# Another order of the engines' work in the third stage of a four-layer kernel: first normalisation on VectorE, the feed-forward's transposes and the routing places moved up

### Which function is being tuned?

```python
x = x + _L0_gnn_ref(_layernorm(x), adj, ...)      # graph convolutions
x = x + _L0_ffn_ref(_layernorm(x), ...)           # recurrence over the nodes
x = x + _L1_gnn_ref(_layernorm(x), adj, adj, ...)
x = x + _L1_ffn_ref(_layernorm(x), ...)

def _L1_gnn_ref(x, ...):
    xp = jnp.einsum('mn,bnf->bmf', L_norm, x)
    h = relu(_layernorm(xp @ Wc + bc, g1, be1))
    x1 = h + x
    q, k, v = x1 @ Wq, x1 @ Wk, x1 @ Wv                      # 4 heads of 32
    attn = softmax(where(adjacency > 0, q k^T / sqrt(hd), -1e9))
    x2 = _layernorm(x1 + (attn v) @ Wo + bo, g2, be2)
    m = gelu(x2 @ W1 + b1) @ W2 + b2
    return _layernorm(x2 + m, g3, be3)

def _L1_ffn_ref(x, ...):
    shared = gelu(x @ W1s + b1s) @ W2s + b2s
    rw = softmax(x @ Wr)                                     # 8 experts, top 2
    routed = sum of the two chosen experts' feed-forwards, weighted
    return shared + routed
```

### Which lines change?

All of it is in the third stage, and every group passes the same operations. On TensorE the routing places and the transposes of x2n (own feed-forward) move ahead of the last two shared feed-forward products. On ScalarE the normalisation to x2n moves ahead of the second shared activation, and the copy of its transposes ahead of the third; the first normalisation (`c_xn`) leaves ScalarE. On VectorE `c_xn` comes between the choice of experts and their places; the sum `c_x1t` moves from the end of a round into the next round, behind `c_res2`; `c4_gained` and `c_x3` move ahead of `c_h` and of the reciprocal `c_inv`; the statistics for the last normalisation move ahead of `c_ot`; and the last normalisation `c_x4n` moves ahead of the sum `e_y`. GpSimd no longer computes the shift for `c_xn`, and takes the fifth deviation before the last three row writes instead of after them; the second comes after five instead of six.

```diff
@@ semaphore tables: the steps in their new order, c_xn under ca_dve, c1_neg_mean and c1_shift gone
...
@@ GpSimd
                 if exists(s0, n0):
-                    inverse_deviation(0, s0, n0, with_shift=True)
+                    inverse_deviation(0, s0, n0)
...
                 if exists(s3, n3):
-                    scatter(s3, 3, 6)
+                    scatter(s3, 3, 5)
                 if exists(s0, n0):
                     inverse_deviation(1, s0, n0)
-                if exists(s3, n3):
-                    scatter(s3, 6, 8)
                 if exists(s2, n2):
                     inverse_deviation(4, s2, n2)
+                if exists(s3, n3):
+                    scatter(s3, 5, 8)
@@ VectorE
                     V.tensor_tensor(squares(block_mid), squares(psum[:, 7, :]), row("bo"), ALU.add).then_inc(marks("c_res2"), 1)
+                if g1:
+                    dve.wait_ge(*done("c_relu", s1, n1))
+                    dve.wait_ge(*done("c_xnt_psum", s1, n1))
+                    V.tensor_tensor(block_in, block_in, psum[:, 5, :], ALU.add).then_inc(marks("c_x1t"), 1)
...
                     choose(s3, n3)
+                if g0:
+                    dve.wait_ge(*done("c1_rstd", s0, n0))
+                    if g1:
+                        dve.wait_ge(*done("c_xnt_psum", s1, n1))
+                    normalize(0, squares(kept_x(s0)), squares(normed_x), "c_xn")
+                if g3:
                     place(s3, n3)
...
                     group_moments(3, "c4_moments")
+                if g2:
+                    (c4_gained, then c_x3, as below)
                 if g0:
                     dve.wait_ge(*done("c_h_psum", s0, n0))
                     V.tensor_tensor(squares(conv_out), squares(psum[:, 7, :]), row("bc"), ALU.add).then_inc(marks("c_h"), 1)
...
                     V.reciprocal(sums_inv[:], sums[:]).then_inc(marks("c_inv"), 1)
-                if g2:
-                    dve.wait_ge(*done("c4_moments", s2, n2))
                 if g0:
                     dve.wait_ge(*done("c2_stats", s0, n0))
-                if g2:
-                    for b in range(WIDE):
-                        last = V.scalar_tensor_tensor(squares(block_ff)[:, b, :], squares(block_ff)[:, b, :], moments[:, 3, b, 0:1],
-                                                      row("g3")[:, 0, :], ALU.subtract, ALU.mult)
-                    last.then_inc(marks("c4_gained"), 1)
...
                     group_moments(1, "c2_moments")
-                if g2:
-                    dve.wait_ge(*done("c4_gained", s2, n2))
-                    dve.wait_ge(*done("c4_rstd", s2, n2))
-                    dve.wait_ge(*done("c_x_be3", s2, n2))
-                    dve.wait_ge(sem("out_stored", s2), 16 * n2 - 15)
-                    for b in range(WIDE):
-                        last = V.scalar_tensor_tensor(squares(kept_y(s2))[:, b, :], squares(block_ff)[:, b, :], rstd[:, 3, b:b + 1],
-                                                      squares(kept_x(s2))[:, b, :], ALU.mult, ALU.add)
-                    last.then_inc(marks("c_x3"), 1)
-                if g1:
-                    (c_ot)
                 if g2:
                     dve.wait_ge(*done("c_x3", s2, n2))
                     group_stats(4, squares(kept_y(s2)), "c5_stats")
...
                     group_moments(4, "c5_moments")
+                if g1:
+                    (c_ot)
                 if g0:
                     dve.wait_ge(*done("c2_rstd", s0, n0))
                     normalize(1, squares(conv_out), squares(conv_out), "c_hn")
-                if g3:
-                    (e_y)
                 if g2:
...
                     normalize(4, squares(kept_y(s2)), routed[:, s2 % SLOTS, :, 0:P], "c_x4n")
-                if g0:
-                    (c_x1t)
+                if g3:
+                    (e_y)
@@ ScalarE
                 shared_up(0)
+                if g2:
+                    normalized(2, s2, n2, squares(block_mid), squares(block_mid), "c_x2n")
                 shared_up(1)
                 copied("c_q", queries, 7)
                 copied("c_k", keys, 4)
-                if g2:
-                    normalized(2, s2, n2, squares(block_mid), squares(block_mid), "c_x2n")
                 copied("c_v", values, 5)
-                shared_up(2)
-                shared_up(3)
                 if g2:
                     act.wait_ge(*done("c_x2t_psum", s2, n2))
                     A.activation(mid_columns, psum[:, 6, :], ACT.Identity, bias=column("be2"), scale=column("g2")).then_inc(marks("c_x2t"), 1)
+                shared_up(2)
+                shared_up(3)
...
-                if g0:
-                    if g1:
-                        act.wait_ge(*done("c_xnt_psum", s1, n1))
-                    normalized(0, s0, n0, squares(kept_x(s0)), squares(normed_x), "c_xn")
                 for h in range(HEADS - 1):
                     exps(h)
@@ TensorE
                 if g3:
-                    shared_up(2)
-                    if g0:
-                        pe.wait_ge(*done("c_x2", s0, n0))
-                    shared_up(3)
+                    (routing places: wait for d_chosen, five small products)
                 if g2:
                     pe.wait_ge(*done("c_x2n", s2, n2))
...
                     transposes(psum[:, 6, :], squares(block_mid), marks("c_x2t_psum"))
+                if g3:
+                    shared_up(2)
+                    if g0:
+                        pe.wait_ge(*done("c_x2", s0, n0))
+                    shared_up(3)
                 if g2:
                     pe.wait_ge(*done("c_x2t", s2, n2))
                     (products c_up0, c_up1)
-                if g3:
-                    (routing places)
```

More of the change, by code:

```diff
@@ L105, in build @@
             "cc_psum": ("c_x2t_psum", "c_up0_psum", "c_up1_psum", "c_ff_psum", "c_x4t_psum", "d_logits_psum"),
-            "cd_psum": ("e_up0_psum", "e_up1_psum", "e_up2_psum", "e_up3_psum", "d_places_psum", "e_down_psum"),
-            "ca_act": ("c_hs", "c_xn", "c_xp"),
+            "cd_psum": ("e_up0_psum", "e_up1_psum", "d_places_psum", "e_up2_psum", "e_up3_psum", "e_down_psum"),
+            "ca_act": ("c_hs", "c_xp"),
             "cb_act": ("c_relu", "c_q", "c_k", "c_v", "c_exp0", "c_exp1", "c_exp2", "c_exp3", "c_pt0", "c_pt1", "c_pt2", "c_pt3", "c_inv_wide"),
@@ L116, in build @@
                        "d_slot0", "d_slot1", "d_slots", "d_den", "d_inv", "d_w", "e_y"),
-            "ca_pool": ("c1_var", "c1_neg_mean", "c1_rstd", "c1_shift", "c2_var", "c2_rstd"),
+            "ca_pool": ("c1_var", "c1_rstd", "c2_var", "c2_rstd"),
             "cb_pool": ("c_x_be3",),
@@ L918, in one_round @@
                     group_moments(3, "c4_moments")
+                if g2:
+                    dve.wait_ge(*done("c4_moments", s2, n2))
+                    for b in range(WIDE):
+                        last = V.scalar_tensor_tensor(squares(block_ff)[:, b, :], squares(block_ff)[:, b, :], moments[:, 3, b, 0:1],
+                                                      row("g3")[:, 0, :], ALU.subtract, ALU.mult)
+                    last.then_inc(marks("c4_gained"), 1)
+                    dve.wait_ge(*done("c4_gained", s2, n2))
+                    dve.wait_ge(*done("c4_rstd", s2, n2))
+                    dve.wait_ge(*done("c_x_be3", s2, n2))
+                    dve.wait_ge(sem("out_stored", s2), 16 * n2 - 15)
+                    for b in range(WIDE):
+                        last = V.scalar_tensor_tensor(squares(kept_y(s2))[:, b, :], squares(block_ff)[:, b, :], rstd[:, 3, b:b + 1],
+                                                      squares(kept_x(s2))[:, b, :], ALU.mult, ALU.add)
+                    last.then_inc(marks("c_x3"), 1)
                 if g0:
@@ L926, in one_round @@
                     V.reciprocal(sums_inv[:], sums[:]).then_inc(marks("c_inv"), 1)
-                if g2:
-                    dve.wait_ge(*done("c4_moments", s2, n2))
                 if g0:
                     dve.wait_ge(*done("c2_stats", s0, n0))
-                if g2:
-                    for b in range(WIDE):
-                        last = V.scalar_tensor_tensor(squares(block_ff)[:, b, :], squares(block_ff)[:, b, :], moments[:, 3, b, 0:1],
-                                                      row("g3")[:, 0, :], ALU.subtract, ALU.mult)
-                    last.then_inc(marks("c4_gained"), 1)
-                if g0:
-                    if not g2:
-                        carry_wait(5)
-                    group_moments(1, "c2_moments")
-                if g2:
-                    dve.wait_ge(*done("c4_gained", s2, n2))
-                    dve.wait_ge(*done("c4_rstd", s2, n2))
-                    dve.wait_ge(*done("c_x_be3", s2, n2))
-                    dve.wait_ge(sem("out_stored", s2), 16 * n2 - 15)
-                    for b in range(WIDE):
-                        last = V.scalar_tensor_tensor(squares(kept_y(s2))[:, b, :], squares(block_ff)[:, b, :], rstd[:, 3, b:b + 1],
```

(47 more changed lines are left out.)

### What did one profiled run look like?

The page is one execution under the profiler, slowest core; times in us unless marked ns, Lnnn a source line. Parts: engine busy times, 40 slices in busy tenths (PEclk is TensorE's granted clock), DMA queues, the critical chain, the costliest instruction groups (busy, mean ns, idle before and its releaser), DMA issues.

```text
span 2357.7 us, 46153 instructions
## 1 busy us (share of the span) xinstructions
PE 1932.5 (82%) x14120; PEld 1440.4 (61%) x14152; DVE 1307.6 (55%) x5657; ACT 1348.8 (57%) x3313; POOL 1044.1 (44%) x1618
## 2 busy tenths in 40 slices
PE   5999766666578888888888888898659999999970
PEld 4777544444466666666666666676537777777750
DVE  4666555555456666666666656676434444444436
ACT  4888644444477667676766777777424444444430
POOL 3666311111135545454545545555425555555550
PEclk9999999999799999999999999999879999999985
DMA  2222320000001110111011101110132222222259
GB/s 60 72 71 71 98 54 0 0 0 0 1 10 34 37 39 26 32 38 38 26 32 39 38 25 35 37 38 29 33 74 72 71 72 72 72 72 71 72 215 408
DMA packets 124141, 134.43 MB, mean 57 GB/s; under 512 B 19392, under 2 KB 101696, under 8 KB 119872
## 3 DMA queue, kind: packets, MB, share of 16 engines
q1 hardware_dynamic: 103152, 94.65, 13.1%
q0 software_dynamic: 17408, 36.21, 4.5%
q10 hardware_dynamic: 3408, 1.48, 0.3%
HBM read 68.51 MB, written 63.77 MB: 56 GB/s over the span
## 4 chain that ended last, share of the span: by engine, by line
PE 33%; issue 23%; POOL 21%; ACT 9%; DVE 9%; DMA 2%; POOLq 0%; SPq 0%; DVEq 0%; ACTq 0%
PE psum L1605 11%; PE psum L1599 11%; POOL routed_rows L556 9%; POOL rstd L547 5%; PE psum L1374 3%; PE psum L1275 2%; DMA room<-routed_out 2%; ACT room L1151 2%; ACT room L1155 2%; POOL rstd L491 2%; DVE room L763 2%; DVE room L758 2%; DVE room L756 2%; POOL rstd L543 1%; POOL room L572 1%
## 5 line engine op out<-in xcount | busy, mean ns | idle before, releaser
L609 POOL DMA_INDIRECT routed_out<-room,row_token x288 | 286.4, 994 | 77.2 <-issue 66.8
L556 POOL DMA_INDIRECT routed_rows<-routed,row_idx x256 | 253.1, 989 | 67.4 <-issue 67.4
L1605 PEld LDWEIGHTS psum<-room 128*128 128x128 f32 x2304 | 265.7, 192 | 17.2 <-issue 17.2
L1605 PE MATMUL psum<-room 128*128 128x128 f32 x2304 | 268.8, 275 | 0.0
L1599 PE MATMUL psum<-room 128*128 128x512 f32 x576 | 254.5, 595 | 0.0
L1275 PE MATMUL psum<-ident,room 128*128 128x128 f32 x1408 | 199.8, 281 | 52.6 <-ACT room L1103 20.0
L498 POOL TENSOR_TENSOR starts<-ones 128x1 f32<-128x1 f32 x104 | 20.7, 199 | 472.2 <-DVE routed L856 294.7
L1266 ACT ACTIVATE room<-psum,room 128x512 f32<-128x512 f32 x288 | 197.9, 687 | 54.4 <-PE psum L1599 54.4
L1275 PEld LDWEIGHTS psum<-ident,room 128*128 128x128 f32 x1408 | 161.9, 143 | 105.0 <-issue 30.1
L1374 PEld LDWEIGHTS psum<-room,gate_v 128*128 128x128 f32 x768 | 98.7, 196 | 190.9 <-DVE room L763 189.8
L1374 PE MATMUL psum<-room,gate_v 128*128 128x128 f32 x768 | 122.6, 297 | 106.3 <-DVE room L763 106.3
(11 more groups left out here) (245 smaller groups left out, 4496.3 us busy)
## 6 DMA issues: line engine op xcount, KB each, us to landing
routed<-routed_rows SPq DMA_DIRECT2D x72, 264.0 KB, 3.1
room<-routed_out SPq DMA_DIRECT2D x16, 1024.0 KB, 17.1
room<-in_x SPq DMA_DIRECT2D x32, 256.0 KB, 3.0
x_scratch<-room SPq DMA_DIRECT2D x32, 256.0 KB, 3.0
room<-x_scratch SPq DMA_DIRECT2D x32, 256.0 KB, 2.7
y_scratch<-room SPq DMA_DIRECT2D x32, 256.0 KB, 2.3
states<-y_scratch SPq DMA_DIRECT2D x8, 1024.0 KB, 14.1
out<-states SPq DMA_DIRECT2D x8, 1024.0 KB, 15.8
```

Of the source, the lines that this page charges most:

```text
L556: pool.indirect_dma_start(routed_dram, bass.IndirectOffsetOnAxis(ap=row_idx[:, s % SLOTS, b, k:k + 1], axis=0), routed[:, s % SLOTS, b, :] ...
L609: pool.indirect_dma_start(parts_dram, bass.IndirectOffsetOnAxis(ap=row_token[:, s, a:a + 1], axis=0), squares(tile(s, 11))[:, a, :], None) ...
L1605: last = T.matmul(squares(bank(s, 1))[:, a, :], squares(tile(s, 12 + c))[:, a, :], tile(s, 6)[:, c * P:(c + 1) * P], start=(a == 0 and c = ...
```

### How long did it take before?

| | |
|---|---|
| median of 3 runs | 2364.64 us (2361.36 to 2367.58) |
| profiled execution | 2359.78 us, span 2357.7 us |
| granted TensorE clock, mean | 0.949 |
| busy, share of the span | PE 82%, PEld 61%, ACT 57%, DVE 55%, POOL 44% |

### What did the forecast say?

TensorE was taken to set the third stage's pace; waits of 1.47 + 1.04 + 0.1 = 2.6 us a round, times 31 full rounds, gave 81 us saved and a forecast of 2284 us, range 2225 to 2330.

### Did it help?

Change in run time: -5.5%.

The kernel after the change takes 2236.49 us (median of 4 runs, 2235.36 to 2237.7), before it 2366.11 us in the same comparison: a ratio of 0.9449 with an interval of 0.9431 to 0.9467, or 129.6 us. The profiled execution took 2237.7 us, its span is 2235.9 us, 121.8 us shorter than before.

A forecast was written before the change was run, and what follows sets the result against it.

The forecast's parts named there:

- TensorE paces the stage: Third stage: TensorE sets the pace, busy 29.45 of 33.30 us in a round-long stretch, ScalarE 23.09, VectorE 21.08.
- The first wait: TensorE waiting for ScalarE's copy of the own feed-forward's transposes: 1.47 us a round, to be filled by over 1.5 us of work.
- The second wait: TensorE waiting for the last normalisation on VectorE: 1.04 us a round, predicted to go.
- the two reasons given for its going: Last normalisation on VectorE: it loses the residual store ahead of it and gets its deviation before the remaining row writes.
- a danger: VectorE: convolution's bias and reciprocal now stand behind the sum waiting for GpSimd's power, so little of 0.79 us counted.
- The third wait: TensorE waiting for ScalarE's copy after the Laplacian product: 0.79 us a round, of which 0.1 was counted as gained.
- The clock: TensorE's granted clock at 1.00 instead of 0.95: up to 1.7 us a round more, only widening the range downwards.
- The rival: GpSimd's unmoved row writes and power hold VectorE; TensorE loses the 2.6 us again plus 0.5 a round: 2380 us; slower 0.07.

### Why was the prediction right, and where its sum was too small?

**The main cause.** The kernel is 129.6 us faster (2366.1 to 2236.5) because TensorE, which sets the pace of the third stage, no longer waits in three places of each round. The largest part comes from the end of the round: with all of the new order there, and nothing else of the change, the kernel before took 73.8 us less. There the edit that counts most is one on GpSimd: the fifth deviation, the one of the last normalisation (0.2 us of addition and 1.1 of power), is now computed ahead of the last three row writes and no longer behind them. With only that order put back the kernel took 2320.8 us, 84.3 us more: the deviation came 3.85 us after the one before it instead of 1.30, VectorE's last normalisation idled 1.97 us for it, TensorE waited up to 1.6 us in each round for its result, and in 12 of the 24 rounds without a turn of the program's loop its clock fell. It does not act alone: the deviation needs the last sum and its statistics, which VectorE now takes earlier, and with only these back at their old place the kernel took 2269.3 us, 32.9 more. With the end of the round wholly old it took 2312.7, so with late statistics the order on GpSimd, together with the new places of the residual sum and of the attention input's sum, is worth 43.4 us and not 84.3.

**TensorE paces the stage: right.** In a quiet round, one at the full granted clock and without a turn of the program's loop, it was busy 28.06 of 31.94 us and is busy 27.65 of 28.50.

**The first wait, for ScalarE's copy of the feed-forward's transposes, was put at 1.47 us a round, to be filled by shared products and routing places: right.** With transposes, places and copies at their old places the quiet round was 1.37 us longer and the kernel took 2278.5 us, 42.0 more.

**The second wait, for the last normalisation, was put at 1.04 us: the mechanism was right, the size was not.** This is the term that was mis-sized: the quiet round changed by 1.71 us when this part alone was done and by 1.69 when it alone was undone. The 1.04 was the mean of the idle time on the wait list, and that list falls short in two things. TensorE's rows overlap and their ends are modelled, so the idle column said 1.17 us in a quiet round where the starts of the transposes show 1.39 us lost (2.27 against 0.88). And the transposes ahead of it waited 0.30 us for the second normalisation; that shows in the starts (0.52 us behind the last product against 0.22), and the list of TensorE's matmuls has it in 2 of 21 rounds (0.4 us in all), the list of its weight loads in all 21 (7.0 us). The Trainium skill (Perfetto Trace Analysis, "Summary: the profiler window per engine type") says that TensorE's recorded end is an estimate; the trace agrees, by this 1.17 against 1.39.

Of the two reasons given for its going, one holds: the deviation ahead of the row writes. The other, that the residual sum no longer stands in front, does not: before, VectorE was past that sum and still idled 0.55 us for the deviation, and with it and the attention input's sum back at their old places the wait stayed away. Those two were worth 16.7 us by another way: the choice of experts comes earlier. A third edit, the last sum and its statistics ahead of the convolution's bias, was read only as a danger; put back, it cost 32.9 us, since the deviation needs those statistics first.

**The third wait, for the copy behind the Laplacian product, was counted at 0.1 of its 0.79 us: too cautious.** With the first normalisation back on ScalarE a quiet round was 0.54 us longer, and the kernel took 2250.1 us, 13.6 more. The wait for the reciprocal of the attention's sums, for which the prediction wrote off the rest, is real: TensorE waits up to 0.6 us for it, and by the starts it takes 0.36 us a quiet round out of the 0.90 us that the earlier exponentials gain, and not nearly all of it.

**The clock, up to 1.7 us a round, was named, but only in the range.** Before, 9 of 24 rounds outside the turns of the loop ran at about 0.95 and took 1.65 us more, 15 us in all; after, none did. It belongs to the sum, and to the same wait: the drops came back whenever the wait before the last transposes did (14 of 24 rounds with the whole end of the round put back, 12 with the row writes, 2 with the last sum, where 0.6 us of the wait returned), and not with the 1.5 us wait at the copy of the transposes.

**The rival, that GpSimd's row writes and power do not move, hold VectorE's bias, reciprocal and attention output, and so cost TensorE 3.1 us a round (2380 us), did not happen.** What it named is there, but small: in a quiet round of the kernel after, VectorE idles 0.55 us for the fourth deviation, ahead of the sum that the bias and the reciprocal now stand behind, and all that TensorE loses at the reciprocal is the 0.36 us above. The deviation that mattered was the fifth, and that one did move.

**The sum.** In the profiled executions: 29 rounds at 3.40 us less are 98.6 us; the clock's drops 14.9; five turns of the loop -3.3 (34.24 us a turn where the quiet round is 28.43, before 36.98 with 31.83); the first two counted rounds 4.0. Outside the counted rounds it is 7.7: the pipeline drains 12.2 us faster (99.9 us before, 87.7 after, from the last counted maximum to the first row that the routed experts write), its first maximum comes 3.2 us later, and the routed experts take 1.3 us longer. That is 121.9 of the 121.8 us between the spans. The other 7.8 us of the measured 129.6 are in the main that the profiled execution of before lay 6.3 us under the median of its runs, and that of after 1.2 us over. That execution of before had a mean granted clock of 0.949; the 14 runs of the same kernel beside the experiments had 0.940 to 0.948. So the clock's share of the 129.6 us is probably more than 14.9; the drops in those runs were not counted. The prediction counted 31 rounds at 2.6 us, 81 us; its 2284 us lay 48 us too high, and the time fell near the low end of the range.

### What carries over to other kernels?

Measure what a wait costs on TensorE from start to start, against the same stretch without the wait, and look at the waits of the weight loads too; at the last normalisation the idle column was short by 0.2 us, and a wait of 0.3 us ahead of it was on it in 2 of 21 rounds only. On an engine that works in order, a small operation that another engine waits for should stand ahead of a row of long ones that nobody waits for: 1.3 us of deviation ahead of three row writes of 1.3 us each was worth 84.3 of the 129.6 us here. That number holds with the rest of the change in place: edits that stand in one chain do not add, and what one is worth is known only beside the others. A part that removes a wait may also remove the clock drops that followed it; count the rounds with a drop before summing.

### What did the runs show of the hardware?

GpSimd is held by each indirect row write for 0.99 us and starts the next 0.3 us later, and small operations of its own wait behind them though their inputs are there: with the old order of the row writes alone, VectorE's statistics for the fifth deviation ended at 1224.20 us, and its addition started at 1227.03, right behind the second write. The Trainium skill (PSUM — Partial Sum Buffer, "Engine vs sequencer instructions") says that the queues of ScalarE, VectorE and GpSimd are strictly first in, first out; the trace agrees, by the 3.85 us between two powers with two row writes in between, against 1.30 without.

The granted clock of TensorE fell after short gaps. In one round of the kernel before, at a clock of 0.95 (start, us, idle before it):

```profile
1218.73 0.66 PE L1275 MATMUL psum<-ident,routed 128*128 128x128 f32 x4 [1.09 <-DVE routed L814]
...
1220.06 1.06 PE L1572 MATMUL psum<-w_L_ffn_Wr,room 128*128 128x8 f32 x8 [0.24 <-ACT room L1241]
1220.97 3.29 PE L1429 MATMUL psum<-room,up_w 128*128 128x512 f32 x4
1224.06 1.43 PE L1450 MATMUL psum<-room,w_L_gnn_Wq 128*128 128x512 f32 x2
```

The four products after the router's took 3.29 us, in the round of the kernel after 1.96: the lower of the two levels, 1.2 instead of 2.4 GHz, for most of them. What went ahead was the wait, four transposes, another short wait and the router's products of 8 columns. The same sequence left the clock at 1.00 in other rounds, and why in these and not in those stays open. A gap of 1.5 us ahead of full products did not lower it: with that wait alone put back, none of the 24 rounds outside the turns of the loop was below 1.00.

Every turn of the loop costs: in the kernels before and after, TensorE idles 2.7 to 3.2 us with no releaser in the profile, and the four products behind that take 3.5 to 3.8 us instead of 1.96; the round is 5.8 us longer than a quiet one after the change, 5.2 before. No part of the change touches it, and none of the runs tried to.
